# Attention stages of an eight-core transformer kernel: another order of a tile's projections, rotation, transposes and output halves

**Profiler page.** How to read it: one execution, slowest core, us unless ns; L and a number is a source line. 1 busy time by engine, 2 the same in 40 slices (tenths; PEclk the granted TensorE clock), 3 DMA queues, 4 the chain that set the end, 5 groups by cost and what they waited for, 6 DMA issues and landing times.

```text
span 4011.2 us, 61953 instructions; the slowest of 8 cores (3995.9 to 4011.2 us)
## 1 busy us (share of the span) xinstructions
PE 3396.8 (85%) x20256; PEld 1642.1 (41%) x20256; DVE 1743.8 (43%) x3415; ACT 1277.4 (32%) x2474; POOL 1014.7 (25%) x1079
## 2 busy tenths in 40 slices
PE   3887599997885999987889788849999788679999
PEld 1444244443442444433444344424444344334444
DVE  2776422215775322233465567743221367632222
ACT  2665111104552111114344355521111255412120
POOL 3333332213332331201000133333221233233120
PEclk8998799998996999987899889969999899789999
DMA  5002391940002974723000300029366000259292
GB/s 94 28 23 22 38 120 11 84 61 1 2 2 22 96 73 65 93 47 46 18 22 22 90 1 2 2 26 135 30 63 82 1 2 2 22 61 108 37 149 74
DMA packets 413564, 188.18 MB, mean 47 GB/s; under 512 B 379414, under 2 KB 379670, under 8 KB 413260
## 3 DMA queue, kind: packets, MB, share of 16 engines
q0 software_dynamic: 394272, 137.63, 33.5%
q1 hardware_dynamic: 18988, 46.59, 3.6%
HBM read 304.77 MB, written 16.79 MB: 80 GB/s over the span
## 4 chain that ended last, share of the span: by engine, by line
PE 65%; DVE 12%; issue 9%; ACT 5%; DMA 4%; POOL 3%; DVEq 1%; SPq 0%; ACTq 0%; POOLq 0%
PE PS L841 27%; PE PS L830 15%; PE PS L716 4%; PE PS L783 3%; DVE a_c L1126 3%; DMA m_w1b<-fw 3%; PE PS L757 2%; PE PS L984 2%; DVE a_at L1151 2%; DVE a_rn L1134 2%; POOL m_nrm L586 2%; PE PS L1010 2%; PE PS L998 1%; PE PS L768 1%; PE PS L705 1%
## 5 line engine op out<-in xcount | busy, mean ns | idle before, releaser
L841 PE MATMUL PS<-m_ln,m_w1b 128*128 128x512 bf16 x5504 | 1213.9, 382 | 23.2 <-DVE m_ln L1270 7.9
L841 PEld LDWEIGHTS PS<-m_ln,m_w1b 128*128 128x128 bf16 x5504 | 538.8, 98 | 692.8 <-issue 59.5
L1198 DVE SCALAR_TENSOR_TENSOR m_h<-PS,c_b1a,m_gbf 128x512 bf16<-128x512 f32 (+1 forms) x352 | 264.1, 750 | 878.3 <-ACT m_gbf L1553 878.3
L830 PE MATMUL PS<-m_w2b,m_h 128*128 128x512 bf16 (+1 forms) x2816 | 622.5, 379 | 0.0
L573 POOL DMA_DIRECT2D m_w1b<-fw x352 | 310.3, 890 | 971.8 <-PE PS L841 969.7
L1553 ACT ACTIVATE m_gbf<-PS,c_b1g 128x512 bf16<-128x512 f32 (+1 forms) x352 | 241.8, 687 | 979.2 <-PE PS L841 979.1
L1515 ACT ACTIVATE a_ex<-PS,a_mx 128x640 bf16<-128x640 f32 (+4 forms) x512 | 374.1, 731 | 444.3 <-DVE a_mx L1143 359.4
L716 PE MATMUL PS<-a_wqkv,a_xs 128*128 128x512 bf16 x1536 | 413.4, 399 | 18.5 <-DMA a_wqkv<-fw_qkv 7.7
L830 PEld LDWEIGHTS PS<-m_w2b,m_h 128*128 128x128 bf16 (+1 forms) x2816 | 266.3, 98 | 347.6 <-issue 44.1
L1143 DVE TENSOR_REDUCE a_mx<-PS 128x1 f32<-128x640 f32 (+4 forms) x512 | 375.7, 734 | 40.2 <-PE PS L748 29.2
L1151 DVE TENSOR_TENSOR a_at<-PS,c_maskf 128x640 bf16<-128x640 bf16 (+4 forms) x512 | 229.1, 447 | 342.3 <-PE PS L757 335.6
(11 more groups left out here) (155 smaller groups left out, 3279.1 us busy)
## 6 DMA issues: line engine op xcount, KB each, us to landing
m_w1b<-fw POOLq DMA_DIRECT2D x336, 256.0 KB, 7.7
m_w2b<-fw POOLq DMA_DIRECT2D x84, 256.0 KB, 17.1
a_wqkv<-fw_qkv POOLq DMA_DIRECT2D x32, 384.0 KB, 15.8
n_xio<-x SPq DMA_DIRECT2D x16, 512.0 KB, 4.4
x_xr<-x SPq DMA_DIRECT2D x16, 512.0 KB, 4.7
x2spill<-c_X SPq DMA_DIRECT2D x16, 512.0 KB, 2.6
x_xr<-x2spill SPq DMA_DIRECT2D x16, 512.0 KB, 6.0
y<-c_X SPq DMA_DIRECT2D x16, 512.0 KB, 6.9
```

Of the source, the lines that this page charges most:

```text
L830: i = e.matmul(reg, self.h2[0:kj, j, tt * 128:(tt + 1) * 128], self.w2b[0:kj, j, oh * 512:(oh + 1) * 512], start=(j == 0), stop=(j == NH - 1))
L841: i = e.matmul(reg, w[:, fc, :], self.ln2[:, fc, off:off + 512], start=(fc == 0), stop=(fc == NF - 1))
L1198: e.scalar_tensor_tensor(self.h2[0:wj, j, th * 512:(th + 1) * 512], self.pa[r % 3][0:wj, :], self.b1a_pp[0:wj, l * NH + j:l * NH + j + 1], ...
```

**Old kernel.**

- time, median of 3 runs (lowest, highest): 4307.21 us (4026.64, 4367.02)
- profiled execution: its own time, and its span: 4012.72 us, 4011.2 us
- TensorE matmul busy (share of the span): 3396.8 us (85%)
- VectorE, ScalarE, GpSimd busy: 1743.8 us (43%), 1277.4 us (32%), 1014.7 us (25%)
- chain of waits: TensorE, VectorE, issue, ScalarE, DMA, GpSimd: 65%, 12%, 9%, 5%, 4%, 3%
- TensorE busy from 100 to 500 us (first attention stage and what follows): 302.83 us of 400, granted clock 0.88
- TensorE busy from 500 to 720 us (MLP): 218.47 us of 220, granted clock 1.00

**Computes.**

```python
def _layer(x, wqkv, qs, ksc, wo, ...):            # 8 heads of 64, window 512
    h = shift_token(x)                            # second half of the columns from the token before
    q, k, v = split(h @ wqkv); to_heads(...)
    q = l2norm(q) * qs;  k = l2norm(k) * ksc
    q, k = rotary_xpos(q, k)
    o = local_attention(q, k, v)                  # softmax over the 512 keys before and the own one
    x = x + o @ wo
    ...                                           # layer norm, gated MLP
x = x + 0.5 * _L0_ffn_ref(_layernorm(x), ...)
x = x + _L0_attn_ref(_layernorm(x), ...)          # linear attention
x = x + 0.5 * _L0_ffn_ref(_layernorm(x), ...)
```

**Modification.** In every tile the work is put into other slots. TensorE: the v projection goes whole into slot 2 (it was halved over 2 and 3), the transposes of the output of the tile before follow it there (they were in 3), the first output half goes to the start of slot 3 (it was in 4), and the transposes of the next input go behind the slot's probabilities in slot 6. VectorE: both rotations are in slot 1, the second behind the mask, squares are summed in slot 2, the layer norm of the input moves from slot 0 to 3, the second residual to the start of slot 7. ScalarE: squares come before the copy of the head's result, the v copy is in slot 1's list, the copy of the output transposes stands at the head of slot 2 and the root at the head of slot 3, both ahead of the exponential. GpSimd: the column copy moves by one tile, the cast behind the multiplication.

```diff
--- before.py
+++ after.py
@@ -474,23 +474,24 @@
         self.pool_cast(e, cl, 0)
         self.pool_cast(e, cl, 1)
         self.pool_xcol(e, cl, 0)
-        self.pool_xcol(e, cl, 1)
-        self.pool_add(e, g0)
+        self.pool_add(e, g0, 0)
+        self.pool_add(e, g0, 1)
         self.pool_mul(e, g0)
         for t in range(NT):
             g = g0 + t
             if t:
                 self.pool_norm(e, g - 1)
             if t < NT - 1:
-                self.pool_add(e, g + 1)
+                self.pool_xcol(e, cl, t + 1)
+                self.pool_add(e, g + 1, 0)
+                self.pool_add(e, g + 1, 1)
                 self.pool_mul(e, g + 1)
+                if t < NT - 2:
+                    self.pool_cast(e, cl, t + 2)
             else:
 
                 e.wait_ge(s["a_v"], g + 1)
                 self.pool_w1(e, cl, 0, W1B)
-            if t < NT - 2:
-                self.pool_cast(e, cl, t + 2)
-                self.pool_xcol(e, cl, t + 2)
         self.pool_norm(e, g0 + NT - 1)
 
     def pool_cast(self, e, cl, t):
@@ -508,14 +509,13 @@
             e.wait_ge(s["a_xs"], g + 1)
             e.tensor_copy(self.xs[:, 1 - t % 2, :, 0:1], self.xs[:, t % 2, :, 128:129]).then_inc(s["a_xc"], 1)
 
-    def pool_add(self, e, g):
-        s = self.sems
-        if g:
+    def pool_add(self, e, g, k):
+        s = self.sems
+        if g and k == 0:
             e.wait_ge(s["a_mul"], g)
-        for k in range(2):
-            e.wait_ge(s["a_c2"], 2 * g + k + 1)
-            e.tensor_add(self.qs[:, k * 512:(k + 1) * 512], self.c1[:, k * 512:(k + 1) * 512],
-                         self.c2[:, k * 512:(k + 1) * 512]).then_inc(s["a_add"], 1)
+        e.wait_ge(s["a_c2"], 2 * g + k + 1)
+        e.tensor_add(self.qs[:, k * 512:(k + 1) * 512], self.c1[:, k * 512:(k + 1) * 512],
+                     self.c2[:, k * 512:(k + 1) * 512]).then_inc(s["a_add"], 1)
 
     def pool_mul(self, e, g):
         s = self.sems
@@ -658,6 +658,7 @@
                     self.pe_av(e, cl, i - 1)
                 self.pe_fill(e, cl, t, h, 1)
                 self.pe_pT(e, cl, i)
+                self.pe_fill(e, cl, t, h, 2)
         self.pe_av(e, cl, last)
         self.pe_oT(e, g0 + NT - 1)
         for oh in range(2):
@@ -666,31 +667,32 @@
     def pe_fill(self, e, cl, t, h, part):
 
         s, g, n = self.sems, cl * NT + t, t + 1
-        lo, hi = (0, 4) if part == 0 else (4, 8)
         at = (h, part)
         if n < NT:
-            if h == 0:
-                if part == 0 and t:
+            if at == (0, 0):
+                if t:
                     e.wait_ge(s["res"], 2 * g - 2)
-                self.pe_qkv(e, cl, n, 0, self.bank[6], lo, hi)
-            elif h == 1:
-                self.pe_qkv(e, cl, n, 1, self.bank[7], lo, hi)
-            elif at == (2, 1):
+                self.pe_qkv(e, cl, n, 0, self.bank[6], 0, 4)
+            elif at == (0, 1):
+                self.pe_qkv(e, cl, n, 0, self.bank[6], 4, 8)
+            elif at == (1, 0):
+                self.pe_qkv(e, cl, n, 1, self.bank[7], 0, 4)
+            elif at == (1, 1):
+                self.pe_qkv(e, cl, n, 1, self.bank[7], 4, 8)
+            elif at == (2, 0):
                 e.wait_ge(s["a_c2"], 2 * g + 3)
-                self.pe_qkv(e, cl, n, 2, self.bank[6], 0, 4)
-            elif at == (3, 0):
-                self.pe_qkv(e, cl, n, 2, self.bank[6], 4, 8)
+                self.pe_qkv(e, cl, n, 2, self.bank[6], 0, 8)
             elif at == (5, 0):
                 self.pe_qkT(e, g + 1)
-            elif at == (6, 1) and n + 1 < NT:
+            elif at == (6, 2) and n + 1 < NT:
                 e.wait_ge(s["a_qk"], g + 2)
                 self.pe_xT(e, cl, n + 1, self.tb[7])
         if t:
-            if at == (3, 1):
+            if at == (2, 0):
                 if n < NT:
                     e.wait_ge(s["a_c2"], 2 * g + 4)
                 self.pe_oT(e, g - 1)
-            elif at == (4, 1):
+            elif at == (3, 0):
                 if n < NT:
                     e.wait_ge(s["a_vc"], g + 2)
                 self.pe_wo(e, g - 1, 0, self.bank[6])
@@ -1091,23 +1093,23 @@
             g = g0 + t
             for h in range(FH):
                 i = g * FH + h
+                if h == 7 and t:
+                    self.dve_res(e, g - 1, 1, self.bank[6])
                 if i < last:
                     self.dve_max(e, cl, i + 1)
-                if h == 0 and cl == 0 and t + 3 < NT:
-                    self.dve_ln0(e, t + 3)
+                if h == 1 and t < NT - 1:
+                    self.dve_rot(e, cl, t + 1, 0)
                 if h == 1 and t:
                     self.dve_rc(e, g - 1)
-                if h == 1 and t < NT - 1:
-                    self.dve_rot(e, cl, t + 1, 0)
                 if h == 2 and t < NT - 1:
-                    self.dve_rot(e, cl, t + 1, 1)
-                if h == 3 and t < NT - 1:
                     self.dve_ssq(e, g + 1)
                 if h == 5 and t:
                     self.dve_res(e, g - 1, 0, self.bank[6])
-                if h == 6 and t:
-                    self.dve_res(e, g - 1, 1, self.bank[6])
+                if h == 3 and cl == 0 and t + 3 < NT:
+                    self.dve_ln0(e, t + 3)
                 self.dve_at(e, i)
+                if h == 1 and t < NT - 1:
+                    self.dve_rot(e, cl, t + 1, 1)
         self.dve_rc(e, g0 + NT - 1)
         for oh in range(2):
             self.dve_res(e, g0 + NT - 1, oh, self.bank[6 - oh])
@@ -1452,17 +1454,18 @@
             g = g0 + t
             for h in range(FH):
                 i = g * FH + h
+                if h == 2 and t:
+                    self.act_of(e, g - 1)
+                if h == 3 and t < NT - 1:
+                    self.act_rn(e, g + 1)
                 if i < last:
                     self.act_exp(e, i + 1)
+                if h < 2 and t < NT - 1:
+                    self.act_sq(e, g + 1, h)
                 if i > g0 * FH:
                     self.act_av(e, i - 1)
-                if h < 2 and t < NT - 1:
-                    self.act_sq(e, g + 1, h)
-                if h == 3 and t < NT - 1:
-                    self.act_rn(e, g + 1)
+                if h == 1 and t < NT - 1:
                     self.act_v(e, g + 1, self.bank[6])
-                if h == 3 and t:
-                    self.act_of(e, g - 1)
                 if h == 4 and cl == 0 and t + 3 < NT:
                     self.act_ln0(e, t + 3)
                 if h == 5 and t < NT - 1:
```

**Outcome.** The kernel now needs 3.0% less time.

| | before | after |
|---|---|---|
| time, median (lowest, highest) | 4166.93 us (4022.87, 4367.02) | 3940.7 us (3898.05, 4206.19) |
| ratio, 95% interval | | 0.9698 (0.964 to 0.9756): faster, about 121 us of 4012.72 |
| profiled execution: its own time, and its span | 4012.72 us, 4011.2 us | 3898.05 us, 3896.5 us |

What follows compares the result with a forecast made beforehand. No engine is full; the loop from scores to values and each engine's list order bind a tile. 45 tiles at 1.5 us and 13 at 0.3 make about 70 us, kept at 60: 4013 to 3953 us, range 3890 to 4040.

Steps and rivals of the forecast that it cites:

- the price of a later tile: Tile of the later attention stages: about 1.5 us gained in each of some 45 tiles.
- The 10 us that it kept back: Whole kernel: about 70 us of summed gain cut to 60 us, for waits that the layout misses.
- the first stage: First attention stage: layer norm moves into slot 3 before the mask, leaving perhaps 0.3 us gain in each of 13 tiles.
- The old tile was priced at 19.88 us: Attention tile before the change: 19.88 us between slot 4's scores at 303.40 and again at 323.28.
- Slots 1 to 4: Attention tile, output half and its wait leave slot 4: about 9.8 us instead of 11.1 us.
- The late mask of slot 2: VectorE: second rotation (1.34 us) and squares (1.21 us), run back to back, put this mask late.
- the exponential behind two copies: ScalarE: the exponential of slot 3 stands behind the v copy and the output copy; no separate size given.
- Slots 6 and 7: End of an attention tile: these slots give back some 0.5 us.
- Slot 5: Attention tile: this slot waits about 0.2 us more for q and k.
- The slower side: Slots 1 to 3: ScalarE and VectorE stall the loop 2 us more in each of 60 tiles, 4130 us; slower by over 2%: 0.08.

**Why the prediction was wrong.**

The forecast was 60 us faster (3953 us, ratio 0.985, range 3890 to 4040); the change brought about 121 us (ratio 0.9698, interval 0.964 to 0.9756). The two profiled executions differ by 115 us, and the sums below are of these two. The direction was right, and so was the place, the later stages; the size was half.

The main cause of the outcome: in the three later attention stages the moved fills take TensorE's long waits out of a tile, which shortens a full tile (one of the 10 of a stage between its short first and last ones) by 2.45 us at the full clock (19.76 to 17.31 us) and, since the clock then no longer falls in it, by another 0.76 us (20.52 to 19.76 us). The three stages fell by 37, 40 and 38 us, 115 us together.

The step that failed is the price of a later tile. The sum let 45 tiles of these stages gain 1.5 us each, 67 us; a full tile gained 3.21 us, and the stages 115 us. An estimate of the parts: some 30 us are the clock, which the sum did not hold at all (so much did the same three stages fall when only TensorE's waits were filled in the old kernel), and the other 85 us are the shorter tile, which the sum had some 17 us too small. The 10 us that it kept back for waits missed by the layout did not come either, and the first stage brought a loss of 2 us where it had a gain of 4.

- **The old tile was priced at 19.88 us, from one tile without a clock fall.** This term was wrong in kind. The average later tile took 20.52 us, because behind the waits of slot 4 (1.10 us for the copy of the output transposes, 0.70 us for a mask) TensorE's granted clock fell from 2.4 to 1.2 GHz in 21 of 30 tiles; in one of them the output half took 1.66 us instead of 1.02 us. That this costs time, and how much, was shown on the old kernel with nothing moved: 20 useless transposes a tile in those waits took 40 us off (ratio 0.9901). Of these, 30 us lie in the three later stages. The sum held no such term.
- **Slots 1 to 4: forecast 9.8 us instead of 11.1, measured 9.18 us** (5.70 us from the scores of slot 1 at 1093.76 to those of slot 3 at 1099.46, and 3.48 us from 1082.32 to 1085.80 for slots 3 and 4). The mechanism was right: slot 4 went from 3.79 to 1.55 us, slot 2 grew by 0.5 us with the whole v projection. The late mask of slot 2 and the exponential behind two copies held up less than laid out.
- **Slots 6 and 7: forecast 0.5 us, measured 1.2 us** (4.64 us before, 3.42 us after). Moving the input's transposes and the second residual alone, in the old kernel, gave 0.8 us a tile at the full clock, 0.5 us on average and 28 us in all (ratio 0.9931). The scores at the two ends of these slots, before and after:

```profile
308.68 0.39 PE L745 MATMUL PS<-a_kf,a_qf 64*128 64x512 bf16 x1
...
313.32 0.39 PE L745 MATMUL PS<-a_kf,a_qf 64*128 64x512 bf16 x1
```

```profile
1087.57 0.39 PE L747 MATMUL PS<-a_kf,a_qf 64*128 64x512 bf16 x1
...
1090.99 0.39 PE L747 MATMUL PS<-a_kf,a_qf 64*128 64x512 bf16 x1
```

- **Slot 5: forecast 0.2 us worse for q and k, measured 0.28 us.** Right. All these slots are read from one tile each, of the first stage before and of the second after, whose difference is 2.74 us (19.88 to 17.14); the means at the full clock differ by 2.45 us.
- **The first stage: forecast 0.3 us a tile better.** Its full tiles gained about that (20.49 to 20.03 us), but the stage as a whole took 1.9 us more: its first two tile times grew from 17.3 and 17.9 us to 21.2 and 21.7 us. VectorE's layer norm in slot 3 holds the mask back, TensorE idles 1.96 us and then runs an output half at 1.89 us. With that layer norm put back in slot 0 a full tile took 19.14 us and the first two 18.8 and 17.5 us; on the whole kernel this could not be told from the change (0.9678, interval 0.9659 to 0.9697). What keeps the tile from 17.3 us was not isolated; the trace points to ScalarE's part of the layer norm, 1.24 us with TensorE waiting 0.76 and 0.64 us behind it.
- **The slower side did not come.** It had 4130 us if ScalarE and VectorE, held up in slots 1 to 3, stalled the loop by 2 us a tile. These slots took 7.63 us after and 7.31 us before, with an output half added to them.
- **No single move carries the gain.** With the output path alone put back (transposes and their copy to slot 3, first output half to slot 4) the ratio was 0.9944, with the squares and the root alone put back 1.0013. At the full clock each costs only 1.2 to 1.3 us a tile, but each leaves TensorE a wait of 1.3 to 1.7 us, and with it the clock falls in 20 or 24 of 30 tiles. That the fall is the other half, and that the idle time brings it on, was shown with the squares put back: filling the wait with 20 transposes that nothing uses brought the tile from 19.77 to 18.45 us and the time from 4025.69 to 3955.75 us. The other moves (both rotations in slot 1, ScalarE's squares before the head's result, GpSimd's order) were not tried alone, so their shares are not known.

The Trainium skill, "TensorE: Matmul & The Clock Gate", section "What's actually happening", has two levels of this clock, 1.2 and 2.4 GHz; the trace agrees, with 1.02 us against 1.86 to 1.89 us for the same four matmuls. The Trainium skill's section "A second HAM failure mode: psum-queue depth-cycling", on the same page, tells of a kernel in which frequent short idle times between groups of matmuls make the clock swing, which costs throughput. The trace agrees here: with waits of 1.1 to 1.7 us the clock fell in 20 to 24 of 30 tiles, and filling them took 40 us off the kernel before.

**What to carry to other kernels.**

Where an order of work leaves TensorE a long wait in each round (here 1.1 to 1.7 us of about 20), look at the durations of the same matmuls behind it, over many rounds and not one: the mean of the rounds, not a clean one, is the price of the old order. Each of two parts, undone alone, lost over three quarters of the gain here, since either left such a wait; so the worth of one part is not its share of the whole, and parts of a reordering are to be judged together. A cheap test of how much the clock costs is to fill the gap with matmuls that nothing uses.

**What the runs showed of the hardware.**

Adding matmuls made a kernel faster: 1280 more transposes on TensorE took 1% off the old kernel (0.9901), 1200 more took 70 us off the kernel with the squares put back. The clock did not fall behind every wait of the same length (a wait of 1.10 us was followed by 1.02 us at one tile and 1.66 us at the next), so half-clock rows come in some rounds and not in others. Nor does it take a wait of a microsecond: after the change the longest wait in the full tiles of the second stage was 0.9 us and no row of theirs was slow, but at the stage's end the clock fell behind several shorter waits close together (five transposes of 0.44 us take 0.72 us in the last row).

```profile
1195.99 0.32 PE L770 MATMUL PS<-a_v,a_at 128*128 128x65 bf16 x5 [0.60 <-DVE a_at L1153]
1196.64 0.44 PE L759 MATMUL PS<-c_ident,a_ex 128*128 128x128 bf16 x5 [0.34 <-ACT a_avs L1527]
...
1198.00 0.43 PE L770 MATMUL PS<-a_v,a_at 128*128 128x65 bf16 x5 [0.54 <-DVE a_at L1153]
1198.24 0.72 PE L759 MATMUL PS<-c_ident,a_ex 128*128 128x128 bf16 x5
```
